# A two-layer adapter and expert kernel: other order of the first loads and products, and of the last group's down product

## Chip, cores and metric

The kernel runs on one core of a Trainium2 chip. The metric is the device time of one execution in microseconds. Five engines of the core appear below: TensorE (PE, with its weight loads as PEld), VectorE (DVE), ScalarE (ACT), GpSimd (POOL) and SyncE (SP), which issues the plain DMA transfers.

## What is computed

4096 tokens (128 sequences of 32) of width 256 pass two layers, each an adapter block (cond) with a residual expert block (ffn) behind it. Cut to its core:

```python
# layer 0
gate = x @ Wg + (x @ Ag[idx]) @ Bg[idx]          # likewise up; idx: one of 8 adapters for each sequence
h    = silu(gate) * up                            # width 1024
h    = h @ Wd + (h @ Ad[idx]) @ Bd[idx]
x    = x + sum over the top 2 of 8 experts of share * expert(h)
# layer 1
y    = x @ W.T + scaling * (x @ A[idx].T) @ Bm[idx].T
base_up, base_gate = y @ w_up.T, y @ w_gate.T     # width 704
mixed = sum over the token's two experts e of c_e * silu(base_up + lo_up_e) * (base_gate + lo_gate_e)
out   = mixed @ w_down.T + sum over e of (c_e * h_e) @ down_A[e].T @ down_B[e].T
x     = x + out
```

## The kernel before

**Numbers.** Every fp32 operand is split into a high part, rounded by a cast to the matrix format, and a low part, the rest. `mm3` (L102) makes a product of three matmuls: high weights by low data, low weights by high data, high by high. Its lines L105, L106 and L107 therefore carry nearly all matmuls of the trace. The cast is ScalarE's, the subtraction VectorE's or GpSimd's.

**Stages.** `program` (L1998) first has a block of its own in which SP loads three constants (`cf` with the expert numbers, the bf16 identity `ident`, the fp32 identity `ident_f`) and waits for them, L2015 to L2021. Then come `phase_1` (first adapter block and routing), `phase_2` (its experts, gathered tile by tile) and `phase_3` (layer 1). Phases 1 and 3 go over 8 groups of 512 tokens. The instructions of each engine stand in an order written out by hand; semaphores hold the engines together.

**The start, `phase_1`.** SP loads the first group's x, then the first piece of the packed weights `w0` (512 columns, the adapters), the adapter indices (`idx`, L381), the constants `ck` and `cb`, and then the ten other pieces of `w0` (L385): seven of 1152 columns (576 KB each), then 128, 448 and 136 KB. ScalarE makes the high parts with `split_weights` and `split_x` (L564, L569). VectorE begins at L769: it waits for `idx` and for the constants, makes `mask` (L771), then the low parts of piece 0, of x and of piece 1 (L653, L657), then masks and splits the adapter products. TensorE waits for `w_lo` and in `adapters` for `x_lo`, then makes the 12 matmuls of `adapters(0)`, and in `body` a `gate_up` (18 matmuls) for each of 8 blocks of the hidden width; block c needs the weight pieces up to c + 1. In the first group VectorE makes these pieces' low parts one block ahead of their use, and behind `hidden` of block 0 it runs `make_turner(0)` (L755), which waits for `ck_in` and copies `ident_f` into `turner`. The bf16 `ident` itself is first used in `phase_3`.

**The end, `phase_3`.** The hidden width 704 is six blocks, of which the last is half. For each block TensorE makes a `base` product, `first_slot` and `delta` (adapter products of the token's first and second expert), `down_a` twice (the adapter product of the first slot's part, `i` = 0, and of the mixed part, `i` = 1), and `down`, the product with `w_down`, in two halves `o` (together 12 matmuls of 256 columns a block). `down_b` closes a group: it needs `t_lo`, which VectorE and ScalarE make from the `down_a` sums (`mask_t`, `join_t`, `split_t`: L1845, L1849, L1738, L1853). VectorE's `add` (L1858) and the store follow. The groups are pipelined: `body(t, ...)` (L1626) mixes group t with what is left of group u = t - 1. In the last call, with `this` false, only the rest of group 7 is left, and it runs `delta(u, 5)`, `down_a(u, 3, 1)`, `down_a(u, 4, 0)`, `down_a(u, 5, 0)`, `down_a(u, 4, 1)`, `down_a(u, 5, 1)`, then all twelve half blocks of `down`, then `down_b`. `down_a(u, c, 1)` and `down(u, o, c)` wait for `mix_lo`, GpSimd's low part of the mixed block (L1953), which comes behind `delta`, ScalarE's silu, VectorE's products and mix, and ScalarE's cast.

Of the kernel before, what the change touches and what calls it, by code (L numbers as in the profile page):

```python
# [280 lines left out]
def phase_1(nc, A, big, signals):  # L281
# [11 lines left out]
    with ExitStack() as memory:  # L293
# [82 lines left out]
        with nc.Block() as block:  # L376
            @block.sync
            def _(sp):
                sp.dma_start(xraw[:, :, :], x_v[:, :, 0:G]).then_inc(x_in, 16)
                sp.dma_start(raw[:, cuts[0][0]:cuts[0][1]], A["w0"][:, cuts[0][0]:cuts[0][1]]).then_inc(raw_in[0], 16)  # L380
                sp.dma_start(idx, A["idx0"].partition_broadcast(P)).then_inc(idx_in, 16)  # L381
                sp.dma_start(ck[:, :], A["ck"]).then_inc(ck_in, 16)
                sp.dma_start(cb[:, :], A["cb"]).then_inc(ck_in, 16)
                for n, (a, b) in enumerate(cuts[1:]):
                    sp.dma_start(raw[:, a:b], A["w0"][:, a:b]).then_inc(raw_in[n + 1], 16)  # L385

                def store(t):
                    reach_then(sp, rows_taken, (t + 1) * SUB, sp_passed)
                    sp.dma_start(h_v[:, bass.ds(t * SUB, SUB), :], rows[:, :, :]).then_inc(stored, 16)

                def body(t, first, last):
                    if not last:
                        reach_then(sp, x_lo, t + 1, sp_passed)
                        sp.dma_start(xraw[:, :, :], x_v[:, :, bass.ds((t + 1) * G, G)]).then_inc(x_in, 16)
                    if first:
                        return
                    for j in range(PIECES):
                        n = (t - 1) * PIECES + j
                        reach_then(sp, piece_lo, n + 1, sp_passed)
                        sp.dma_start(stage[:, j % 2, :], A["wm"][:, bass.ds(n * PM, PM)]).then_inc(piece_in[j % 2], 16)  # L400
                        if j == 1:
                            store(t - 1)

                over_groups(sp, body)
                store(NG - 1)
                sp.wait_ge(stored, 16 * NG)

            @block.tensor
            def _(pe):
                def adapters(t):  # L410

                    pe.wait_ge(x_lo, t + 1)
                    reach(pe, lists_made, t)
                    for j in range(2):
                        if j == 1:
                            reach(pe, h_done, t * C0)
                        out = (pm, pair[1][0])[j]
                        for k in range(KD):
                            last = mm3(pe, out[:, :], w(W0_A + (j * KD + k) * P), x(k), k == 0, k == KD - 1)
                        last.then_inc(xa_done, 1)  # L420
# [73 lines left out]
                def body(t, first, last):  # L494
# [28 lines left out]
                        adapters(t + 1)  # L523
                    down(t, C0 - 1)

                pe.wait_ge(w_lo, 1)
                adapters(0)
                over_groups(pe, body)
                g = NG - 1
                adapted(g)  # L530
# [118 lines left out]
            def _(dve):  # L649
# [5 lines left out]
                def split_x(t):  # L655
                    dve.wait_ge(x_hi, t + 1)
                    nc.vector.tensor_tensor(xl[:, :, :], xraw[:, :, :], xh[:, :, :], ALU.subtract).then_inc(x_lo, 1)  # L657
# [96 lines left out]

                def make_turner(part):  # L755
                    if part == 0:
                        dve.wait_ge(ck_in, 32)
                        for k in range(KD):
                            nc.vector.tensor_copy(turner[:, k, 0:P], big["ident_f"][:, :]).then_inc(turner_made, 1)
                        nc.vector.memset(lists[:, :], 0.0).then_inc(lists_made, 1)  # L760
                        nc.vector.memset(upto[:, :], 0.0).then_inc(turner_made, 1)
                        nc.vector.tensor_copy(number[:, :], ck[:, CK_TOKEN:CK_TOKEN + SUB]).then_inc(number_made, 1)
                    else:
                        dve.wait_ge(w_lo, len(cuts))
                        for n, router in enumerate(parts(W0_WR, W0_WR + KD * E)):
                            nc.vector.tensor_copy(turner[:, :, P + n * E:P + (n + 1) * E],
                                                  router.rearrange("p (k e) -> p k e", e=E)).then_inc(turner_made, 1)

                dve.wait_ge(idx_in, 16)  # L769
                dve.wait_ge(big["cst_in"], 48)  # L770
                nc.vector.tensor_scalar(mask[:, :], idx, cf[:, 0:1], None, ALU.is_equal).then_inc(mask_made, 1)  # L771
                split_weights(0)
                split_x(0)
                split_weights(1)
                dve.wait_ge(mask_made, 1)
                mask_adapters(0)
# [651 lines left out]
def phase_3(nc, A, big, signals, head):  # L1428
# [3 lines left out]
    with ExitStack() as memory:  # L1432
# [78 lines left out]
        with nc.Block() as block:  # L1511
# [29 lines left out]
            def _(pe):  # L1541
# [78 lines left out]
                def down_b(t):  # L1620
# [2 lines left out]
                        last = mm3(pe, out(b), (tokens(th, b), tokens(tl, b)), w(W1_DB, D), False, True)  # L1623
                    last.then_inc(out_done, 1)

                def body(t, q, prev, this, more, ahead):  # L1626
                    g, u = t + 1, t - 1
                    if this:
                        base(t, 0, q)
                    if prev:  # L1630
                        delta(u, 5)
                    if this:
                        turn(t)
                    if prev:
                        down_a(u, 3, 1)
                        down_a(u, 4, 0)
                    if this:
                        spread(t, 1)
                        spread(t, 0)
                    if prev:  # L1640
                        down_a(u, 5, 0)
                    if this:
                        base(t, 1, q)
                    if prev:
                        down_a(u, 4, 1)
                    if this:
                        spread(t, 2)
                        first_slot(t, 0)
                        spread(t, 4)
                        first_slot(t, 1)  # L1650
                    if prev:
                        down_a(u, 5, 1)
                    if this:
                        spread(t, 3)
                    if prev:
                        down(u, 0, 0, this)
                        for c in range(1, C1):
                            down(u, 0, c, this)
                            down(u, 1, c - 1, this)
                    if this:  # L1660
                        delta(t, 0)
                    if prev:
                        down(u, 1, C1 - 1, this)
                    if this:
                        delta(t, 1)
                    if prev:
                        down_b(u)
                    if not this:
                        return
                    base(t, 2, q)  # L1670
                    if more:
                        head.turn_x(pe, g, added)
                    base(t, 3, q)
                    first_slot(t, 2)
                    if more:
                        head.adapters(pe, g)
                    down_a(t, 0, 0)
                    delta(t, 2)
                    first_slot(t, 3)
                    if more:  # L1680
                        head.project(pe, g)
                    delta(t, 3)
                    base(t, 4, q)
                    if more:
                        head.router(pe, g, 1 - q)
                    first_slot(t, 4)
                    if more:
                        head.turn_logits(pe, g)
                        head.lora_a(pe, g, 1 - q, 0)
                        head.lora_a(pe, g, 1 - q, 1)  # L1690
                    down_a(t, 1, 0)
                    delta(t, 4)
                    down_a(t, 0, 1)
                    base(t, 5, q)
                    down_a(t, 2, 0)
                    first_slot(t, 5)
                    down_a(t, 3, 0)
                    down_a(t, 1, 1)
                    down_a(t, 2, 1)

# [297 lines left out]
def program(nc, A):  # L1998
    with ExitStack() as ctx:
# [12 lines left out]
               "xh": m.sb("xh", [P, KD, G], F32R), "xl": m.sb("xl", [P, KD, G], F32R),  # L2012
               "cst_in": m.sem("cst_in"),
               **{n: m.sem(n) for n in ("sp_passed", "dve_passed", "pe_passed", "pool_passed", "act_passed")}}
        with nc.Block() as block:  # L2015
            @block.sync
            def _(sp):
                sp.dma_start(big["cf"][:, :], A["cf"]).then_inc(big["cst_in"], 16)
                sp.dma_start(big["ident"][:, :], A["ident"]).then_inc(big["cst_in"], 16)
                sp.dma_start(big["ident_f"][:, :], A["ident_f"]).then_inc(big["cst_in"], 16)  # L2020
                sp.wait_ge(big["cst_in"], 48)  # L2021
        with ExitStack() as experts:
            e = Mem(nc, experts, signals, "m")
            with nc.sbuf_tensor("w_raw", [P, W0_COLS], F32) as raw:
# [127 lines left out]
```

## Time and profile before

| | us |
|---|---|
| median of 3 runs | 1216.19 |
| lowest, highest | 1214.58, 1216.29 |
| profiled execution | 1217.12 |
| its span, first to last instruction | 1215.2 |
| PE busy in the span | 1143.1 (94%) |
| DVE, ACT, POOL busy | 700.6, 441.7, 435.3 |

The span is the time between the first and the last instruction that the profile shows; 1.9 us of the profiled execution lie outside. Times in the rows are us from the start of the span. A row of the timeline has start, duration, engine, line, operation, output and inputs, and in brackets the idle time ahead of it with what ended it. Matmul durations overlap: a stream's pace is the distance between two starts.

### The profile page before, as it was taken

The numbers are of one execution on the slowest core, as the hardware profiler recorded it, in microseconds if no ns is written. First come the engines' busy times: TensorE is split into PE (matmuls) and PEld (weight loads), VectorE is DVE, ScalarE is ACT, GpSimd is POOL, SyncE is SP. The second block draws the span as 40 slices with busy tenths as digits, with TensorE's granted clock in tenths as the row PEclk, the third lists the DMA queues.
The fourth block names the chain that finished last, engine by engine and source line by source line (L and its number), as shares of the span: only waits on it lengthen the run. The fifth ranks groups of instructions, "written<-read, shape, count | busy, mean of one in ns | idle before, by whom it ended". The sixth has DMA issues, their size and how long they took to land. (4 is left out here: it accounts for less than half of the span.)

```text
span 1215.2 us, 17746 instructions
## 1 busy us (share of the span) xinstructions
PE 1143.1 (94%) x5842; PEld 950.5 (78%) x5842; DVE 700.6 (58%) x1547; ACT 441.7 (36%) x874; POOL 435.3 (36%) x436
## 2 busy tenths in 40 slices
PE   5999999999999998389999879999999999999997
PEld 4877778787878786289998757878788888888876
DVE  4336353635363635566675656767676768675753
ACT  3332232232323231144453435344434344453421
POOL 0222232313131322086775434344434344432232
PEclk9999999999999999589999989999999999999999
DMA  5010101010110000165555321121212121201010
GB/s 214 1 32 23 46 9 48 5 48 10 43 31 22 14 23 5 37 188 149 153 164 144 96 72 48 35 70 35 71 35 69 35 69 31 74 18 35 1 35 18
DMA packets 52493, 68.56 MB, mean 56 GB/s; under 512 B 5840, under 2 KB 44496, under 8 KB 52432
## 3 DMA queue, kind: packets, MB, share of 16 engines
q1 hardware_dynamic: 45904, 49.94, 13.0%
q0 software_dynamic: 6528, 17.83, 5.6%
q8 instruction: 34, 0.56, 0.2%
q14 instruction: 27, 0.22, 0.1%
HBM read 45.74 MB, written 22.02 MB: 56 GB/s over the span
## 5 line engine op out<-in xcount | busy, mean ns | idle before, releaser
L825 POOL TENSOR_TENSOR p_hl<-p_s,p_hh 128x512 fp32r<-128x512 f32 x64 | 84.1, 1315 | 352.0 <-ACT p_hh L584 352.0
L675 DVE TENSOR_TENSOR p_s<-p_s,p_pair 128x512 f32<-128x512 f32 x64 | 44.0, 687 | 150.8 <-ACT p_s L579 149.7
L1953 POOL TENSOR_TENSOR p_cl<-p_s,p_ch 128x512 fp32r<-128x512 f32 (+1 forms) x48 | 67.9, 1416 | 159.7 <-ACT p_ch L1728 159.7
L579 ACT ACTIVATE p_s<-p_pair 128x512 f32<-128x512 f32 x64 | 38.3, 599 | 233.7 <-PE p_pair L107 233.7
L1826 DVE TENSOR_TENSOR p_s<-p_s,p_pair 128x512 f32<-128x512 f32 (+1 forms) x96 | 65.3, 685 | 87.1 <-ACT p_s L1723 84.0
L1953 POOL TENSOR_TENSOR p_ml<-p_mx,p_mh 128x512 fp32r<-128x512 f32 (+1 forms) x48 | 66.1, 1380 | 101.1 <-ACT p_mh L1733 101.0
L105 PE MATMUL p_pair<-w_xl,w_wh 128*128 128x512 f32 x256 | 102.2, 399 | 0.0
L106 PE MATMUL p_pair<-w_xh,w_wl 128*128 128x512 f32 x256 | 101.3, 396 | 0.0
L107 PE MATMUL p_pair<-w_xh,w_wh 128*128 128x512 f32 x256 | 101.1, 395 | 0.0
L1403 POOL DMA_INDIRECT p_xg<-h,w_tile_tokens x72 | 71.5, 993 | 76.6 <-POOLq L376 36.3
L1723 ACT ACTIVATE p_s<-p_pair 128x512 f32<-128x512 f32 (+1 forms) x96 | 57.2, 596 | 99.6 <-PE p_pair L107 98.0
L1088 POOL DMA_INDIRECT w_xraw<-y,w_h_places x64 | 66.8, 1044 | 58.2 <-DVE w_h_xc L1040 36.4
L1833 DVE TENSOR_TENSOR p_s<-p_s,p_wv 128x512 f32<-128x512 f32 x96 | 80.3, 850 | 4.0 <-ACT p_wv L1716 1.6
L105 PE MATMUL p_pair<-p_ul,w_wh 128*128 128x512 f32 x192 | 76.3, 397 | 3.5 <-DVE p_s L1826 3.5
L106 PE MATMUL p_pair<-p_uh,w_wl 128*128 128x512 f32 x192 | 75.9, 395 | 0.0
L107 PE MATMUL p_pair<-p_uh,w_wh 128*128 128x512 f32 x192 | 75.9, 395 | 0.0
L107 PEld LDWEIGHTS p_pair<-w_xh,w_wh 128*128 128x128 f32 x256 | 48.1, 188 | 11.6
L105 PEld LDWEIGHTS p_pair<-w_xl,w_wh 128*128 128x128 f32 x256 | 48.3, 189 | 10.6
L106 PEld LDWEIGHTS p_pair<-w_xh,w_wl 128*128 128x128 f32 x256 | 48.2, 188 | 10.4
L105 PE MATMUL p_pg<-m_ml,w_xh 128*128 x144 | 53.3, 370 | 1.8 <-issue 1.0
L105 PE MATMUL w_pf<-w_wl,p_mh 128*128 128x256 f32 x192 | 53.8, 280 | 0.0
L107 PE MATMUL w_pf<-w_wh,p_mh 128*128 128x256 f32 x192 | 53.8, 280 | 0.0
(350 smaller groups left out, 3284.2 us busy)
## 6 DMA issues: line engine op xcount, KB each, us to landing
y<-p_yb SPq DMA_DIRECT2D x72, 128.0 KB, 2.2
p_stage<-w SPq DMA_DIRECT2D x36, 121.5 KB, 2.8
w_xraw<-xT SPq DMA_DIRECT2D x8, 512.0 KB, 3.8
h<-p_rows SPq DMA_DIRECT2D x8, 512.0 KB, 3.2
w_h_xc<-x SPq DMA_DIRECT2D x8, 512.0 KB, 4.7
x<-w_h_xc SPq DMA_DIRECT2D x8, 512.0 KB, 3.0
p_yo<-x SPq DMA_DIRECT2D x8, 512.0 KB, 3.9
out<-p_yo SPq DMA_DIRECT2D x8, 512.0 KB, 2.9
```

The lines of the kernel that those rows point to most:

```text
L105: pe.matmul(out, wh, xl, start=start, stop=False, skip_group_check=True)
L106: pe.matmul(out, wl, xh, start=False, stop=False, skip_group_check=True)
L107: return pe.matmul(out, wh, xh, start=False, stop=stop, skip_group_check=True)
L579: nc.scalar.activation(s[:, c % 2, :], pair[c % 2][0][:, :], ACT.Silu).then_inc(s_done, 1)
L675: nc.vector.tensor_tensor(s[:, c % 2, :], s[:, c % 2, :], pair[c % 2][1][:, :], ALU.mult).then_inc(h_done, 1)
L825: nc.gpsimd.tensor_tensor(hl[:, c % RING, :], s[:, c % 2, :], hh[:, c % RING, :], ALU.subtract).then_inc(h_lo, 1)
L1088: pool.indirect_dma_start(self.yg[:, b, k, :], None, self.A["y"][0:tiles * P, :], bass.IndirectOffsetOnAxis(ap=self.places[:, at:at + 1], ...
L1403: nc.gpsimd.indirect_dma_start(xg[:, n % RX, :], None, A["h"], bass.IndirectOffsetOnAxis(ap=big["tile_tokens"][:, n:n + 1], axis=0)).then_ ...
L1723: nc.scalar.activation(s[r(c), c % 2, i, :], up_gate(c)[0], ACT.Silu).then_inc((s0_done, s1_done)[i], 1)
L1826: V.tensor_tensor(sv, sv, up_gate(c)[1], ALU.mult).then_inc((m0_done, m1_done)[i], 1)
L1833: V.tensor_tensor(sv, sv, wv[r(c), q, i, :], ALU.mult).then_inc((c0_done, c1_done)[i], 1)
L1953: nc.gpsimd.tensor_tensor(out, a, b, ALU.subtract).then_inc(sem, 1)
```

## The change

The block of its own for the constants goes away. Its three loads are put among the first loads of `phase_1`: `cf` behind `idx`; `ck`, `cb` and `ident_f` behind the second piece of the weights; `ident` behind the last piece. `ident_f` and `ident` count on `ck_in`, so `make_turner(0)` waits for 64 instead of 32. VectorE makes the low parts of piece 0 and of x ahead of the mask. TensorE makes the 12 matmuls of the first group's adapters by kind: four of high weights by high x as soon as `x_hi` is there, four of low weights behind `w_lo`, four of low x behind `x_lo`.

In `phase_3` the last group's `down` of block 0 is moved into the second last call of `body`, ahead of `down_a(t, 1, 1)`, and the last call becomes `closing(u)`, in which the blocks of `down` stand between the `down_a` products.

```diff
-                sp.dma_start(ck[:, :], A["ck"]).then_inc(ck_in, 16)
-                sp.dma_start(cb[:, :], A["cb"]).then_inc(ck_in, 16)
+                sp.dma_start(big["cf"][:, :], A["cf"]).then_inc(big["cst_in"], 16)
                 for n, (a, b) in enumerate(cuts[1:]):
                     sp.dma_start(raw[:, a:b], A["w0"][:, a:b]).then_inc(raw_in[n + 1], 16)
+                    if n == 0:
+                        sp.dma_start(ck[:, :], A["ck"]).then_inc(ck_in, 16)
+                        sp.dma_start(cb[:, :], A["cb"]).then_inc(ck_in, 16)
+                        sp.dma_start(big["ident_f"][:, :], A["ident_f"]).then_inc(ck_in, 16)
+                sp.dma_start(big["ident"][:, :], A["ident"]).then_inc(ck_in, 16)
...
+                pe.wait_ge(x_hi, 1)
+                both = [(j, k, (pm, pair[1][0])[j], w(W0_A + (j * KD + k) * P)) for j in range(2) for k in range(KD)]
+                for j, k, out, (first_hi, _) in both:
+                    pe.matmul(out[:, :], first_hi, xh[:, k, :], start=k == 0, stop=False, skip_group_check=True)
                 pe.wait_ge(w_lo, 1)
-                adapters(0)
+                for j, k, out, (_, first_lo) in both:
+                    pe.matmul(out[:, :], first_lo, xh[:, k, :], start=False, stop=False, skip_group_check=True)
+                pe.wait_ge(x_lo, 1)
+                for j, k, out, (first_hi, _) in both:
+                    last = pe.matmul(out[:, :], first_hi, xl[:, k, :], start=False, stop=k == KD - 1, skip_group_check=True)
+                    if k == KD - 1:
+                        last.then_inc(xa_done, 1)
...
-                        dve.wait_ge(ck_in, 32)
+                        dve.wait_ge(ck_in, 64)
...
-                dve.wait_ge(idx_in, 16)
-                dve.wait_ge(big["cst_in"], 48)
-                nc.vector.tensor_scalar(mask[:, :], idx, cf[:, 0:1], None, ALU.is_equal).then_inc(mask_made, 1)
                 split_weights(0)
                 split_x(0)
+                dve.wait_ge(idx_in, 16)
+                dve.wait_ge(big["cst_in"], 16)
+                nc.vector.tensor_scalar(mask[:, :], idx, cf[:, 0:1], None, ALU.is_equal).then_inc(mask_made, 1)
                 split_weights(1)
...
+                def down_whole(u, c):
+                    down(u, 0, c, False)
+                    down(u, 1, c, False)
+
+                def closing(u):
+                    delta(u, 5)
+                    down_whole(u, 1)
+                    down_a(u, 3, 1)
+                    down_whole(u, 2)
+                    down_a(u, 4, 0)
+                    down_whole(u, 3)
+                    down_a(u, 5, 0)
+                    down_a(u, 4, 1)
+                    down_whole(u, 4)
+                    down_a(u, 5, 1)
+                    down_whole(u, 5)
+                    down_b(u)
+
                 def body(t, q, prev, this, more, ahead):
                     g, u = t + 1, t - 1
+                    if not this:
+                        return closing(u)
...
                     down_a(t, 3, 0)
+                    if not more:
+                        down_whole(t, 0)
                     down_a(t, 1, 1)
                     down_a(t, 2, 1)
...
-        with nc.Block() as block:
-            @block.sync
-            def _(sp):
-                sp.dma_start(big["cf"][:, :], A["cf"]).then_inc(big["cst_in"], 16)
-                sp.dma_start(big["ident"][:, :], A["ident"]).then_inc(big["cst_in"], 16)
-                sp.dma_start(big["ident_f"][:, :], A["ident_f"]).then_inc(big["cst_in"], 16)
-                sp.wait_ge(big["cst_in"], 48)
```

## Rows read from the trace of the kernel before

**Rows 1.** Page, busy tenths of TensorE in 40 slices of the span.

```profile
PE   5999999999999998389999879999999999999997
```

**Rows 2.** Timeline, SP's DMA issues at the start; the last row groups ten.

```profile
0.75 0.39 SPq L2018 DMA_DIRECT2D w_cf<-cf  x1
...
4.08 0.38 SPq L379 DMA_DIRECT2D w_xraw<-xT  x1
...
6.44 5.61 SPq L385 DMA_DIRECT2D w_raw<-w  x10
```

**Rows 3.** DMA view, single issues at the start: KB, then us from issue to landing.

```profile
w_ident<-ident SPq DMA_DIRECT2D x1, 32.0 KB, 2.1
...
w_raw<-w SPq DMA_DIRECT2D x1, 576.0 KB, 6.2
...
w_raw<-w SPq DMA_DIRECT2D x1, 136.0 KB, 11.5
```

**Rows 4.** Timeline, engines in the first 26 us.

```profile
9.22 1.04 ACT L569 CAST w_xh<-w_xraw 128x1024 fp32r<-128x1024 f32 x1
10.79 0.29 DVE L771 TENSOR_SCALAR p_mask<-p_rows,w_cf 128x128 bf16<-128x128 int32 x1 [10.79 <-DMA p_rows<-idx]
...
12.96 0.77 PE L105 MATMUL p_pm<-w_xl,w_wh 128*128 128x512 f32 x1 [12.96 <-DVE w_xl L657]
...
13.87 1.36 DVE L653 TENSOR_TENSOR w_wl<-w_raw,w_wh 128x1152 fp32r<-128x1152 f32 x1 [1.06 <-ACT w_wh L564]
...
16.49 0.40 PE L107 MATMUL p_pair<-w_xh,w_wh 128*128 128x512 f32 x1
...
17.43 0.39 PE L105 MATMUL p_pair<-w_xl,w_wh 128*128 128x512 f32 x1
...
20.07 1.36 DVE L653 TENSOR_TENSOR w_wl<-w_raw,w_wh 128x1152 fp32r<-128x1152 f32 x1 [0.37 <-ACT w_wh L564]
...
21.63 0.40 PE L105 MATMUL p_pair<-w_xl,w_wh 128*128 128x512 f32 x1
...
22.46 0.69 DVE L675 TENSOR_TENSOR p_s<-p_s,p_pair 128x512 f32<-128x512 f32 x1 [1.03 <-ACT p_s L579]
...
23.69 1.35 DVE L653 TENSOR_TENSOR w_wl<-w_raw,w_wh 128x1152 fp32r<-128x1152 f32 x1
...
25.84 0.39 PE L105 MATMUL p_pair<-w_xl,w_wh 128*128 128x512 f32 x1
```

**Rows 5.** Timeline, engines in the last 25 us.

```profile
1192.76 0.40 PE L105 MATMUL p_pa<-p_ml,w_wh 128*128 128x512 f32 x1
...
1195.60 3.00 POOL L1953 TENSOR_TENSOR p_ml<-p_mx,p_mh 128x512 fp32r<-128x512 f32 x2 [2.09 <-ACT p_mh L1733]
...
1197.43 0.78 PE L105 MATMUL p_pa<-p_ml,w_wh 128*128 128x512 f32 x1 [2.41 <-POOL p_ml L1953]
...
1200.38 0.69 DVE L1845 TENSOR_TENSOR p_ta<-p_pa,p_mk 128x512 f32<-128x512 f32 x1 [3.41 <-PE p_pa L107]
...
1202.48 0.69 DVE L1853 TENSOR_TENSOR w_h_xal<-w_h_xam,w_h_xah 128x512 fp32r<-128x512 f32 x1 [0.69 <-ACT w_h_xah L1738]
...
1204.02 0.28 PE L105 MATMUL w_pf<-w_wl,p_mh 128*128 128x256 f32 x1
...
1208.96 0.28 PE L105 MATMUL w_pf<-w_wl,w_h_xah 128*128 128x256 f32 x1
...
1210.61 1.22 DVE L1858 TENSOR_TENSOR p_yo<-p_yo,w_pf 128x1024 f32<-128x1024 f32 x1 [7.43 <-PE w_pf L107]
```

**Rows 6.** Timeline, TensorE behind idle gaps elsewhere in the span.

```profile
724.31 0.33 PE L926 MATMUL w_pf<-w_ident_f,w_h_xc 128*128 128x128 f32 x1 [3.11 <-DVE w_h_xc L1040]
...
756.47 0.50 PE L105 MATMUL p_pa<-p_cl,w_wh 128*128 128x512 f32 x1 [1.88 <-POOL p_cl L1953]
...
757.36 0.63 PE L105 MATMUL p_pa<-p_ml,w_wh 128*128 128x512 f32 x1
...
1176.27 0.50 PE L105 MATMUL p_pair<-p_ul,w_wh 128*128 128x512 f32 x1 [1.41 <-DVE p_s L1826]
```

## What I expect of the time, and why

> **What bounds the kernel now.** I read the page first: its row of TensorE's busy slices stands at nine tenths or more almost everywhere, and the first slice at five [rows 1]. The last slice hides a gap that only the timeline shows, since a slice is 30 us. The change touches only these two ends, so the rest, bound by TensorE's own order, is taken as a block that moves with them. The second view is the timeline of the first 45 us, with the landing times of the DMA view beside it; the third is the timeline of the last 25 us; the fourth is the rows of TensorE's idle gaps, for the clock.
>
> At the start, SP issues the constants' block from 0.75, and the load of x only at 4.08, after that block's end: 3.33 us later [rows 2]. ScalarE has x split at 9.22 + 1.04 = 10.26. VectorE could go on then, but its first instruction is the mask, which waits for the index load until 10.79; the low parts follow it, and TensorE, whose first product uses the low part of x, starts at 12.96 [rows 4]. From there TensorE is the path: `gate_up` of block 0 at 17.43, block 1 at 21.63, block 2 at 25.84, 18 matmuls of 0.233 us each [rows 4].
>
> At the end, TensorE runs dry for 2.41 us until 1197.43, because `down_a(5)` and `down_a(4)` of the mixed part wait for the mix splits that GpSimd makes from 1195.60 on, while all 72 matmuls of the down product, which could have filled the time, stand behind them in the order [rows 5]. When TensorE resumes, its clock is at 1.2 GHz: the first matmuls take 0.78 us. VectorE's last addition starts at 1210.61, when the matmuls are done.
>
> **The change at the start, part by part.** Without the constants' block the x load goes out at about 0.75 and everything that hangs on SP's order moves by 3.33 us: x is split at 6.93. The mask now stands behind two splits, so the low part of the first weights is made at once after ScalarE's cast (it needs 0.7 us and lies under the cast of x). The products of high parts need neither of the low parts: TensorE starts at 6.93 plus the 0.15 us by which it followed its releaser before, 7.1, which is 5.85 us earlier than 12.96. The 12 adapter matmuls are the same 12 in another order, four of each kind; the low part of x is ready near 8.2, the last four need it near 10.6, so the order has no wait in it. If the clock rises as long after the start as before (12.96 to 16.49, rows 4), the matmuls end and block 0 could start at 11.6.
>
> The other bound of block 0 is the second weight piece, which landed at 6.44 + 6.2 = 12.64 [rows 2, 3]; its two splits were done at 13.87 + 1.36 = 15.23, hidden then. Moved by 3.33 that is 11.9; it stands now behind one small load (the first constants) in place of two larger ones, which may give up to 0.7 back: 11.2 to 11.9. The mask has to be made ahead of this piece's low split; its index load landed at 10.73, now 7.4, so it costs its own 0.3 us in VectorE's idle time. Block 0 therefore starts between 11.6 and 11.9. Behind it VectorE has two masks, two low parts and the third piece's split before block 1; that chain was done at 21.43, 0.2 us ahead of need, and now starts when VectorE leaves the second piece, so I give it 0.2 us: block 1 at 16.0, block 2 ready to run at 20.2. Up to here the gain is 25.84 - 20.2 = 5.6 us.
>
> Then a new wait. `make_turner(0)` waits for `ck_in` at 64 instead of 32, and the fourth load of these is the bf16 identity, which SP now issues last, behind all eleven weight pieces. Before, `make_turner(0)` came after `hidden` of block 0, at 22.46 + 0.69 = 23.15, and waited for nothing [rows 4]; now VectorE is there at about 17.3. The last weight piece (136 KB), the tenth of the issues that end at 6.44 + 5.61 = 12.05 and so issued near 11.6, landed 11.5 us later, at 23.1, though the identity alone, on an empty queue, took 2.1 us [rows 2, 3]. So the queue sets the landing. Moved by 3.33 the last piece lands at 19.75; the first constants and the fp32 identity (17 and 64 KB) are now ahead of it and the identity (32 KB) behind it, 113 KB more. From the landing of the second piece, 12.64, to that of the last, 4168 KB came in 10.4 us, 400 KB a us: 0.28 us for the 113 KB, and I add an estimated 0.2 for their short rows: 20.2. Bounds: 18.2, if the slowest of the 16 queues is less late than before, and 21.3, which is the new issue time (about 9.8) plus 11.5. I take 20.2, nearest to the shifted row. Queued behind the wait on VectorE are the turner's copies (23.15 to 23.69, 0.55 us), the fourth piece's low split (1.35 us), and with it block 2 on TensorE: 20.2 + 0.05 + 0.55 + 1.35 + 0.05 = 22.2, against 20.2. TensorE waits 2.0 us, and of the 5.6 us 3.6 are left. At the bounds it is 5.6 (no wait: the identity by 18.2) and 2.5. What follows on VectorE (2.05 us of work a block against TensorE's 4.2) catches up within a block.
>
> A rule speaks against this part. The Trainium skill, "DMA: Bandwidth & Descriptors", section Queues, rings and completion order, states that each DMA engine takes a row's descriptors in ring order, while completions across engines need not come in issue order. By the first half the identity cannot pass the weights and the wait above is due; a reading by the second half alone, with the 2.1 us of the identity on an empty queue, would give no wait and 5.6 us. The row of the last piece bears out the first.
>
> **The change at the end.** One `down_whole` is 12 matmuls of 256 columns. From 1204.02 to 1208.96 there are 42 of them: 0.118 us each, 1.41 us a block [rows 5]. The first is put in front of `down_a(1, 1)`, ahead of `delta(5)`, and so delays that by 1.41 us; its successor started at 1192.76, now 1194.17. The chain behind `delta` (silu, the product, the mix, ScalarE's cast, GpSimd's splits) moves with it: the two mix splits, 1195.60 to 1198.60, become 1197.01 to 1200.0. TensorE meanwhile has, from 1194.17, in the new order: down block 1 (1.41), `down_a(3,1)` (0.70), block 2, `down_a(4,0)`, block 3, `down_a(5,0)` and then `down_a(4,1)`: 1200.5 against a split done by about 1198.5. Then `down_a(4,1)` 0.70, block 4 1.41, `down_a(5,1)` at 1202.6 against 1200.0. No wait, and no fall of the clock there. `down_a(5,1)` ends at 1203.5. From the end of that matmul to the end of VectorE's last split it was 1200.38 to 1202.48 + 0.69 = 1203.17, 2.8 us [rows 5]; before this lay under the down product, now only block 5 (1.41) covers it. So `down_b` waits until 1206.4 instead of starting at 1204.7, an idle gap of 1.5 us. From `down_b` to VectorE's addition it was 1208.96 to 1210.61, 1.65 us, and a first matmul after a gap takes 0.1 more: 1208.1. Gain 2.5 us. The bounds are 1.4, if the clock falls over the last 12 matmuls (they would take 0.213 each), and 4.1, if the four steps of 2.8 us had no gap to make, which nothing supports. The addition and the store behind it stay as they are.
>
> **Clock.** A stall is dearer if it takes the clock down. Gaps of 1.88 and 2.41 us were followed by the lower level, one of 3.11 us and one of 1.41 us were not [rows 5, 6]. After the 1.88 us the matmul at 757.36 already took 0.63 us instead of 0.40. At the lower level the eight matmuls from 12.96 to 16.49 came 0.44 us apart instead of 0.233 [rows 4]: 1.6 us for a fall that lasts as long. So the two new gaps (2.0 and 1.5 us) may each cost up to 1.6 or 1.1 us, and gaps in the middle may gain or lose their fall when the schedule moves: the three times of before lie 1.7 us apart, about one such fall.
>
> **Rivals.**
> (a) The forecast: a wait for the identity of about 2 us without a fall. Start 3.6, end 2.5: 6.1 us.
> (b) The same with a fall of the clock in one of the new gaps: 6.1 - 1.6 = 4.5 us.
> (c) The identity lands before VectorE needs it, by 18.2: 5.6 + 2.5 = 8.1 us. For it: it landed in 2.1 us on an empty queue. Against: the last piece's 11.5 us.
> (d) The start brings less than half: the first loads of a program pay something that the constants' block paid before, or the identity is as late as 23.8 (from then on the start gains nothing). Some 2.5 us stay: 1213.7.
> (e) Slower: the wait for the identity eats everything. Place: block 2 of the first group. It decides from a landing at 26.3 (20.2 + 6.1), and slower by over 0.2% from 28.7: then 1218.6 or more. Against: the last load of that stretch, the second x, is of 512 KB, and only if that too went first and the queue were slower than before could it be so late.
> That the change doesn't do what it says I leave out: the orders are written out.
>
> **How the numbers follow.** The profiled execution took 1217.12 us, with a span of 1215.2; 1.9 us lie around it and stay. Its span would become 1209.1. The median of the shown runs is 1216.19, and I take the same 6.1 us from that: 1210.1. Cases: (a) 1210.1, 0.42; (b) 1211.7, 0.23; (c) 1208.1, 0.17; (d) 1212.7 to 1214.5, 0.15, half of it within 0.2%; (e) 0.03. The range 1207.4 to 1213.0 takes (a), (b), (c) with 0.7 us on the fast side for a fall in the middle that goes away, and part of (d). A measurement of this kernel tells about 0.2%, 2.4 us, from no change: faster 0.89, same 0.08, slower 0.03.
>
> **What would show it.** In the changed kernel's profile: the x load issued near 0.75; the first matmul at 7.1; block 0 near 11.7, block 1 near 16.0; VectorE idle ahead of the turner's copy with the identity's load as the releaser, until 20.2; block 2 of TensorE near 22.2; no idle ahead of `down_a(4,1)` at the end, one of 1.5 us ahead of `down_b`, and the last addition 2.5 us nearer. I am wrong if the identity lands by 18 (then more is gained), if the first matmul comes clearly after 7.5, or if TensorE waits in the closing order for a mix split.

## The result, and the profile after

The changed kernel takes 1210.62 us, the median of 7 runs (1208.9 to 1212.69), against 1215.03 us for the kernel before in 7 runs on the same chip (1213.95 to 1216.36). The ratio is 0.9963, 95% interval 0.9951 to 0.9974: 4.5 us less, 3.2 to 5.9. Gains here and below are worked out from this ratio; they differ by up to 0.5 us from the differences of the medians. The profiled execution took 1210.45 us with a span of 1208.6, against 1217.12 and 1215.2.

The page's row of TensorE's busy slices for the changed kernel has a 7 in place of the first 5 of [rows 1]; three digits in the middle differ by one:

```profile
PE   7999999999999998399999789999999999999997
```

The timeline of its first 23 us: start, duration, engine, line, operation and tiles, count, and in brackets the idle time ahead with what ended it. It answers to [rows 2] and [rows 4]:

```profile
0.75 0.43 SPq L379 DMA_DIRECT2D w_xraw<-xT  x1
...
7.03 1.22 PE L533 MATMUL p_pm<-w_xh,w_wh 128*128 128x512 f32 x2 [7.03 <-ACT w_xh L583]
...
8.15 0.28 DVE L787 TENSOR_SCALAR p_mask<-p_rows,w_cf 128x128 bf16<-128x128 int32 x1
...
9.62 0.45 SPq L389 DMA_DIRECT2D w_ident<-ident  x1
...
12.05 0.39 PE L105 MATMUL p_pair<-w_xl,w_wh 128*128 128x512 f32 x1
...
16.24 0.47 PE L105 MATMUL p_pair<-w_xl,w_wh 128*128 128x512 f32 x1
...
19.97 0.36 DVE L773 CAST p_turner<-w_ident_f 128x128 fp32r<-128x128 f32 x2 [2.21 <-DMA w_ident<-ident]
20.60 1.35 DVE L667 TENSOR_TENSOR w_wl<-w_raw,w_wh 128x1152 fp32r<-128x1152 f32 x1
22.01 0.50 PE L105 MATMUL p_pair<-w_xl,w_wh 128*128 128x512 f32 x1 [1.33 <-DVE w_wl L667]
```

The load of x goes out 3.33 us earlier, the first product starts 5.93 us earlier, and the mask waits for nothing. Then the identity's load holds VectorE for 2.21 us, and behind it TensorE for 1.33. Block 2 starts at 22.01 instead of 25.84: of the 5.93 us, 3.83 are left. The view of the identity's tile gives its way from issue to landing, 10.3 us; in the constants' block, with one load ahead of it, it had been 2.1 [rows 3]:

```profile
L389 SPq DMA_DIRECT2D w_ident<-ident x1: 445/445/445, 9.6 to 9.6; - x1
...
DMA to landing us min/median/max: 10.3/10.3/10.3
```

The timeline of the last 16 us answers to [rows 5]:

```profile
1196.39 0.40 PE L105 MATMUL p_pa<-p_ml,w_wh 128*128 128x512 f32 x1
...
1201.50 0.69 DVE L1889 TENSOR_TENSOR w_h_xal<-w_h_xam,w_h_xah 128x512 fp32r<-128x512 f32 x1 [0.68 <-ACT w_h_xah L1774]
1202.25 0.39 PE L105 MATMUL w_pf<-w_wl,w_h_xah 128*128 128x256 f32 x1 [1.48 <-DVE w_h_xal L1889]
...
1203.98 1.22 DVE L1894 TENSOR_TENSOR p_yo<-p_yo,w_pf 128x1024 f32<-128x1024 f32 x1 [1.79 <-PE w_pf L107]
```

The adapter product of block 4's mix, `down_a(4, 1)` (1196.39), has no idle time ahead and matmuls of 0.40 us; before, it came behind 2.41 us of idle time, with matmuls of 0.78 and then 0.63 us. `down_b` (1202.25) now waits 1.48 us for the last split.

### The profile page after: what moved, and what is told of

The parts are those of the page before. It is cut to its first block and busy times, and to the rows that moved or that the text cites. A ratio compares the mean times of both kernels' runs of the same rounds, so it can differ in the third digit from the quotient of the medians.

```text
span 1208.6 us, 17733 instructions
## 1 busy us (share of the span) xinstructions
PE 1142.2 (95%) x5842; PEld 949.9 (79%) x5842; DVE 701.8 (58%) x1547; ACT 441.5 (37%) x874; POOL 435.4 (36%) x436
## 5 line engine op out<-in xcount | busy, mean ns | idle before, releaser
L106 PE MATMUL w_pf<-w_wh,p_ml 128*128 128x256 f32 x192 | 53.6, 279 | 0.0
```

Source lines behind the costliest of these rows:

```text
L106: pe.matmul(out, wl, xh, start=False, stop=False, skip_group_check=True)
```

## The experiments

**How the profiles are compared.** I cut each span at two short gaps of TensorE that all these kernels have: the one of 1.49 us at about 475 us, ahead of a `list_pairs` product of phase 1 (L491 of the kernel before), and the one of 1.41 us near 1176. The first stage holds the whole start, the last stage the whole end, and the code between them is the same in all kernels.

### Each part alone

The start alone is the changed kernel without its end:

```diff
-                def down_whole(u, c):
...
-                def closing(u):
...
-                    if not this:
-                        return closing(u)
-                    if not more:
-                        down_whole(t, 0)
```

> The start part of the change alone; the last group's order is that of the kernel before. In the profile of the changed kernel block 2 of the first group starts 3.83 us earlier than before (22.01 against 25.84), and nothing later in the first phase should take that back. Theory one (the two ends add up, and what the medians lack against the two profiled spans is clock falls of the one profiled execution of before): 3.8 us faster, ratio 0.9969, within about 0.7 us. Theory two (the changed start gives something back in the middle, by gaps that now fall badly for the clock): less than 2.5 us. At the end its profile should show the old gap of 2.4 us ahead of the mixed products.

Measured: 1213.06 us against 1216.3 before on this chip, ratio 0.9975 (0.9966 to 0.9984), 3.0 us less (1.9 to 4.1). This lies between the two theories' ranges, 3.1 to 4.5 and less than 2.5, and its interval touches both. The rows of its timeline that count, the start of block 2 and the old gap near the end:

```profile
22.08 0.50 PE L105 MATMUL p_pair<-w_xl,w_wh 128*128 128x512 f32 x1 [1.85 <-DVE w_wl L667]
...
1191.58 0.63 PE L105 MATMUL p_pa<-p_ml,w_wh 128*128 128x512 f32 x1 [2.41 <-POOL p_ml L1967]
```

The end alone is the kernel before with those same lines added:

> The closing order alone; the start is that of the kernel before. The term for the end was read from one execution in which the clock fell in the old gap of 2.4 us; without that fall the six products behind it and the first down products would have been about 1.6 us shorter. Theory one (the fall comes only in part of the executions): the median gains between 0.9 (never a fall) and 2.5 us (always), most likely 1.2 to 1.8, ratio 0.9985 to 0.999. Theory two (the whole 2.5 us is idle time that goes away): 2.5 us, ratio 0.998. In the profile a gap of 1.5 us ahead of the last product and none ahead of the mixed ones.

Measured: 1214.54 us, ratio 0.9983 (0.9974 to 0.9992), 2.1 us less. The interval, 1.0 to 3.2, holds the numbers of both theories, so the time alone does not decide between them. The end of its timeline has the same two steps as the changed kernel's:

```profile
1205.28 0.39 PE L105 MATMUL w_pf<-w_wl,w_h_xah 128*128 128x256 f32 x1 [1.48 <-DVE w_h_xal L1875]
...
1207.01 1.22 DVE L1880 TENSOR_TENSOR p_yo<-p_yo,w_pf 128x1024 f32<-128x1024 f32 x1 [1.79 <-PE w_pf L107]
```

Each part gains by itself, and 3.0 + 2.1 = 5.1 us lies inside the interval of the whole, 3.2 to 5.9. So no loss of one part to the other shows here. Of the 1.0 us that 5.1 lacks from the forecast's 6.1, 0.6 are missing from the start when it is alone and 0.4 from the end.

### Taking the two new waits away

The identity is issued right behind its fp32 twin, ahead of the other weight pieces:

```diff
                         sp.dma_start(big["ident_f"][:, :], A["ident_f"]).then_inc(ck_in, 16)
-                sp.dma_start(big["ident"][:, :], A["ident"]).then_inc(ck_in, 16)
+                        sp.dma_start(big["ident"][:, :], A["ident"]).then_inc(ck_in, 16)
```

> The changed kernel with the bf16 identity issued right behind the fp32 one, ahead of the other nine weight pieces, instead of last. Theory one (block 2 of the first group waits for that load through the turner's wait on VectorE): the load lands near 9.5, VectorE makes the turner at 17.8, block 2 starts at 20.5 instead of 22.01, TensorE without a gap, 1.4 us less than the changed kernel, some 5.9 us less than before. Rival (the fourth weight piece's split is late by its own landing or by ScalarE): block 2 still near 22, no gain over the changed kernel.

Measured: 1209.22 us, ratio 0.9946 (0.9932 to 0.996), 6.6 us under the kernel before (4.9 to 8.3; 5.9 had been expected). The changed kernel itself was not timed on this chip. Its timeline:

```profile
17.73 0.35 DVE L773 CAST p_turner<-w_ident_f 128x128 fp32r<-128x128 f32 x2
...
20.48 0.39 PE L105 MATMUL p_pair<-w_xl,w_wh 128*128 128x512 f32 x1
```

and the tile of the identity:

```profile
L389 SPq DMA_DIRECT2D w_ident<-ident x1: 433/433/433, 4.6 to 4.6; - x1
...
DMA to landing us min/median/max: 4.6/4.6/4.6
```

It lands at 9.2 instead of 19.9, no wait shows on VectorE ahead of the turner, and block 2 starts with no gap, 1.53 us before that of the changed kernel. The wait for the identity is a wait in the queue: the load is the same, only its place differs.

It is also a wait by count and not by need. `turner` is a copy of `ident_f`, and the tile view of `ident` in the changed kernel has its first reader at 700.8 us:

```profile
L1560 PE MATMUL w_pf<-w_ident,w_h_c x32: 219/219/314, 700.8 to 1136.0; 128*22 128x128 bf16 x32
```

VectorE stands still for it from 17.76 on only because both loads count on `ck_in` and the wait is for 64. A semaphore of its own for `ident` should therefore take the wait away with the load left in the last place; that was not run.

At the end, `down_a(5,1)` is put ahead of block 4 of `down`, so that two blocks cover VectorE's last steps instead of one:

```diff
                     down_a(u, 4, 1)
-                    down_whole(u, 4)
                     down_a(u, 5, 1)
+                    down_whole(u, 4)
                     down_whole(u, 5)
```

> The changed kernel with the last mixed adapter product moved ahead of down block 4, so that two down blocks (2.8 us) instead of one lie over the chain that makes the low part for the closing product (2.8 us). Theory one (that chain, not work of TensorE, sets the start of the closing product): its gap of 1.5 us shrinks to 0.2, 1.3 us less than the changed kernel, some 5.8 us less than before. Rival (the mixed block's low part from GpSimd comes too late for the earlier place, 1196.0 against 1197.1 needed): the gap moves ahead of the mixed product and nothing is gained.

Measured: 1208.79 us, ratio 0.9941 (0.9928 to 0.9955), 7.2 us under the kernel before (5.5 to 8.8; 5.8 had been expected). The end of its timeline:

```profile
1199.87 0.69 DVE L1889 TENSOR_TENSOR w_h_xal<-w_h_xam,w_h_xah 128x512 fp32r<-128x512 f32 x1 [0.69 <-ACT w_h_xah L1774]
1200.61 0.39 PE L105 MATMUL w_pf<-w_wl,w_h_xah 128*128 128x256 f32 x1
...
1202.35 1.22 DVE L1894 TENSOR_TENSOR p_yo<-p_yo,w_pf 128x1024 f32<-128x1024 f32 x1 [1.79 <-PE w_pf L107]
```

The gap of 1.48 us is gone, and the last stage takes 35.01 us instead of 36.37. Both edits together:

> The changed kernel with the identity issued early and with the last mixed adapter product ahead of down block 4, both edits that had taken a gap away each. Theory: they lie at the two ends and add up. Profile: no gap at block 2 (start near 20.5) and one of 0.2 to 0.3 us ahead of the closing product; 2.9 us less than the changed kernel measured on the same chip, about 8 us less than before, ratio 0.9934. Rival: a clock fall takes one of them back, ratio 0.995.

On another chip (1215.17 before) this takes 1207.81 us, ratio 0.9942 (0.9928 to 0.9955, which holds the theory's 0.9934 and the rival's 0.995), 7.0 us less, and the changed kernel, run again beside it, 1211.25 us, ratio 0.997 (0.9958 to 0.9982), 3.65 us less:

> The changed kernel as it is, for a comparison on the same chip with the others. From its first timing 4.5 us less than before (3.2 to 5.9); from the start part alone (3.0) and the end part alone (2.1), if these add up, 5.1; from the profiled ends (3.8 and 2.5), 6.3. Theory one (sum of parts, the rest is scatter of clock falls in the middle): 4.5 to 6.3, ratio 0.995 to 0.9963. Theory two (start and end together lose something that neither loses alone): below 4.

That is below 4, the mark of theory two, but its interval, 2.2 to 5.1 us, reaches into theory one's range, so it doesn't decide between them. The two edits bring 1211.25 - 1207.81 = 3.4 us over the changed kernel. By the stages it is 1.5 us at the start (471.82 in this profile against 473.32, the mean of the five profiles with the changed start in the table below; 471.32 with the identity early alone) and 1.4 us at the end (34.99 against 36.36). No other version has short stages at both ends; by its time it is not told from the version with the last edit alone (0.9942 against 0.9941, on two chips). Its two places:

```profile
21.06 0.39 PE L105 MATMUL p_pair<-w_xl,w_wh 128*128 128x512 f32 x1
...
1198.93 0.39 PE L105 MATMUL w_pf<-w_wl,w_h_xah 128*128 128x256 f32 x1
...
1200.65 1.22 DVE L1894 TENSOR_TENSOR p_yo<-p_yo,w_pf 128x1024 f32<-128x1024 f32 x1 [1.77 <-PE w_pf L107]
```

Block 2 comes without a wait, but at 21.06 and not near 20.5: the first products stayed at their slow rate for 6.1 us here and for 5.3 us with the identity early alone.

### What the order of the products is worth

The changed kernel with its loads alone: the mask ahead of the splits again and the first products in the old order.

```diff
-                pe.wait_ge(x_hi, 1)
...
                 pe.wait_ge(w_lo, 1)
...
+                adapters(0)
...
-                split_weights(0)
-                split_x(0)
                 dve.wait_ge(idx_in, 16)
                 dve.wait_ge(big["cst_in"], 16)
                 nc.vector.tensor_scalar(mask[:, :], idx, cf[:, 0:1], None, ALU.is_equal).then_inc(mask_made, 1)
+                split_weights(0)
+                split_x(0)
```

> The changed kernel with the mask ahead of the first splits again and the first adapter products in the old order (low x first), so of the start only the moved loads are left. Theory (the wait for the identity sets block 2, so the order of the products is hidden by it): first matmul near 9.1 instead of 7.03, block 0 near 13.8 instead of 12.05, but block 2 at 22.0 to 22.4, so at most 0.4 us more than the changed kernel. Rival (the order of the products is worth its 2 us): block 2 near 24 and 1.7 us more.

Measured: 1210.95 us, ratio 0.9963 (0.9949 to 0.9977), the same as the changed kernel within the intervals. Its timeline:

```profile
9.47 0.77 PE L105 MATMUL p_pm<-w_xl,w_wh 128*128 128x512 f32 x1 [9.47 <-DVE w_xl L661]
...
20.20 0.36 DVE L763 CAST p_turner<-w_ident_f 128x128 fp32r<-128x128 f32 x2
...
22.95 0.39 PE L105 MATMUL p_pair<-w_xl,w_wh 128*128 128x512 f32 x1
```

The first matmul is 2.44 us later than in the changed kernel, block 2 only 0.94 (between the theory's 0.4 at most and the rival's 2), and VectorE no longer waits ahead of the turner. So most of what the new orders win at the first product is eaten by the wait for the identity. If so, the orders must be worth more once that wait is gone. The same undo in the version with both edits:

> The kernel with both further edits, but with the mask ahead of the first splits and the old order of the first products. Here no wait for the identity hides the order. Theory: block 2 at 22.2 instead of 20.5, 1.7 us more than the kernel with both edits. Rival (the order is worth nothing anywhere, since the second weight piece sets block 0): block 2 at 20.5 to 20.8, no difference.

Measured: 1209.77 us, ratio 0.9959 (0.9945 to 0.9972), 2.0 us above the version with the new orders. Its timeline:

```profile
9.62 0.76 PE L105 MATMUL p_pm<-w_xl,w_wh 128*128 128x512 f32 x1 [9.62 <-DVE w_xl L661]
...
22.57 0.39 PE L105 MATMUL p_pair<-w_xl,w_wh 128*128 128x512 f32 x1
```

Block 2 is 1.51 us later than the 21.06 of the version with both edits, of 2.54 us at the first matmul; the rest is the slow rate of the first products, which here lasted 3.8 us and there 6.1.

### The same two kernels profiled again

The start's term rested on one profile of each kernel, so I took more: three of the kernel before and one more of the changed one.

> The kernel before, one more profile, to see how much of its ends and of its middle is scatter. The two profiled ends gave 6.3 us (start 3.8, end 2.5), the timings of the whole change 3.6 and 4.5. Stages: up to TensorE's first wait after the first phase's groups (476.62 in the first profile, 472.9 in those of the change), from there to the wait in the third phase's last group but one (699.65 in all; 697.4 to 701.2 in the other profiles), and the rest (38.93 before, 36.35 with the change). Theory one (the ends are what the profiles show, the middle scatters with where the clock falls): first stage 476.5 to 477.3, last 38.9, with the lower clock behind the gap of 2.4 us, middle anywhere between 697 and 701. Theory two (the first profile had unusually long ends): first stage below 476, or a last stage of 37.3 without the fall.

> The kernel before again, for the same reading: by theory one first stage 476.5 to 477.3, last 38.9, middle between 697 and 701; by theory two a shorter end or start in one of these profiles.

> The kernel before a third time, for the same reading and with the same numbers as the two others.

> The changed kernel again, for the same reading: by theory one first stage 472.9, last 36.35, middle between 697 and 701, with or without a fall of the clock behind the gap of 3.1 us near 718; by theory two a start or an end that is longer than in its two profiles so far.

They took 1216.49, 1215.91 and 1214.9 us, and 1210.37 us. Two of the three first stages of before are under 476 us, as theory two has it, and one is just at the edge of theory one. The first products in the timelines of the three profiles of before, the first of them also with the mask and the gap near the end; they answer to [rows 4] and [rows 5]:

```profile
9.36 0.29 DVE L771 TENSOR_SCALAR p_mask<-p_rows,w_cf 128x128 bf16<-128x128 int32 x1 [9.36 <-DMA p_rows<-idx]
...
11.60 0.77 PE L105 MATMUL p_pm<-w_xl,w_wh 128*128 128x512 f32 x1 [11.60 <-DVE w_xl L657]
...
1196.96 0.80 PE L105 MATMUL p_pa<-p_ml,w_wh 128*128 128x512 f32 x1 [2.41 <-POOL p_ml L1953]
```

```profile
12.24 0.76 PE L105 MATMUL p_pm<-w_xl,w_wh 128*128 128x512 f32 x1 [12.24 <-DVE w_xl L657]
```

```profile
11.95 0.77 PE L105 MATMUL p_pm<-w_xl,w_wh 128*128 128x512 f32 x1 [11.95 <-DVE w_xl L657]
```

And the changed kernel's new profile:

```profile
20.28 0.36 DVE L773 CAST p_turner<-w_ident_f 128x128 fp32r<-128x128 f32 x2 [2.94 <-DMA w_ident<-ident]
...
22.32 0.50 PE L105 MATMUL p_pair<-w_xl,w_wh 128*128 128x512 f32 x1 [2.03 <-DVE w_wl L667]
...
24.02 0.63 PE L105 MATMUL p_pair<-w_xl,w_wh 128*128 128x512 f32 x1
```

Three profiles of the parts have one of the two starts as well. The end alone has the old start, and its block 2 is the latest of all:

```profile
26.45 0.39 PE L105 MATMUL p_pair<-w_xl,w_wh 128*128 128x512 f32 x1
```

The stages, in us (worked out from the timelines, the last one from the span, which the profile shows to 0.1):

| profile | first stage | middle | last stage | first matmul | block 2 |
|---|---|---|---|---|---|
| before, as shown | 476.62 | 699.65 | 38.93 | 12.96 | 25.84 |
| before, second | 475.56 | 700.26 | 38.78 | 11.60 | 24.80 |
| before, third | 475.77 | 699.47 | 38.86 | 12.24 | 24.95 |
| before, fourth | 476.48 | 697.96 | 38.66 | 11.95 | 25.74 |
| changed, as shown | 472.92 | 699.31 | 36.37 | 7.03 | 22.01 |
| changed, second | 472.86 | 698.41 | 36.33 | 6.96 | 21.99 |
| changed, third | 474.83 | 697.36 | 36.41 | 7.07 | 22.32 |
| end alone (old start, new end) | 477.23 | 698.03 | 36.34 | 12.54 | 26.45 |
| start alone (new start, old end) | 473.02 | 697.40 | 38.88 | 6.82 | 22.08 |
| changed with `down_a(5,1)` ahead (new start) | 472.98 | 699.01 | 35.01 | 6.75 | 22.06 |

By the means of the five profiles with the old start and the five with the new one, the first stage gains 476.33 - 473.32 = 3.0 us; by the five with the old end and the four with the new one, the last gains 38.82 - 36.36 = 2.5 us. Together this is 5.5; the two parts gave 3.0 and 2.1 when timed. From block 2 on, the first stage takes 450.7 to 450.9 us in nine of the ten profiles, old start or new, so the start gains what block 2 gains.

Two things make the start's term smaller than the first pair of profiles has it (3.7 us by the first stage). First, block 2 of the old start scatters from 24.80 to 26.45, and the first profile, with 25.84, lies above the mean. Its mask waits for the index load, until 10.79 there and 9.36 to 10.38 in the other four; in the fourth profile and that of the end alone the first products stay at the slow rate longer, so that block 2 comes late there too. On the mean block 2 comes at 25.56 in the old start and at 22.09 in the new one, which scatters by only 0.3 us: 3.5 us. Second, in one of the five profiles with the new start the clock falls behind the new gap. It is the third of the changed kernel. Its stretches from 22 us (columns: stretch, its length, busy time and count of PE, PEld, DVE, ACT and POOL, granted clock, DMA share, GB/s):

```profile
22.00:23.60 1.60, 1.28 (x6) 1.05 (x6) 1.60 (x3) 0.48 (x1) 1.41 (x1) 0.99 0.00 0
23.60:27.00 3.40, 3.40 (x9) 2.67 (x8) 1.03 (x1) 0.00 (x0) 0.00 (x0) 0.50 0.00 0
```

and the second of them in the first profile of the changed kernel:

```profile
23.60:27.00 3.40, 3.40 (x16) 2.73 (x15) 0.81 (x1) 0.50 (x2) 0.00 (x0) 1.00 0.00 0
```

A granted clock of 0.50, the 1.2 GHz level, and 9 matmuls in the time of 16. The first stage is 474.83 us there, 1.9 more than in the changed kernel's other two: 0.3 come from the later block 2, and 1.6 from the fall (452.5 us from block 2 on, against 450.9). The five gaps are 1.33, 1.48, 1.77, 1.85 and 2.03 us long, and only the one with the longest gap has the fall.

## Why the prediction came out as it did

The forecast of 1210.1 us was 0.5 us off the changed kernel's median of 1210.62, and the sign was right. The gain was forecast at 6.1 us, from a median of 1216.19 that lay 1.2 us above the 1215.03 of the runs beside the changed kernel; it was measured at 4.5 (3.2 to 5.9) and 3.65 (2.2 to 5.1), and the stages give 5.5. So 6.1 lies above both intervals, and that the time was met is in part luck: the base was high. Of the two terms of the sum, the one that was too large is that of the start. By the prediction's steps:

- **The x load and the first product.** Forecast 0.75 and 7.1; 0.75 and 7.03. That the order of loads carries the first product with it held.
- **Block 0 at 11.6 to 11.9, block 1 at 16.0.** They came at 12.05 and 16.24. The rate of the first matmuls rose 4.8 us after the first one, not 3.5 as before. It cost nothing, since the wait behind it covered it: in the second profile block 0 was at 11.50 and block 2 at 21.99 all the same.
- **The wait for the identity.** Landing forecast 20.2, VectorE's copy at 19.97; block 2 forecast 22.2, seen at 22.01; TensorE's wait 2.0 forecast, 1.33 to 2.03 seen. Rival (c), an early landing and 8.1 us, hung on this step, and so it fell. The Trainium skill, "DMA: Bandwidth & Descriptors", section Queues, rings and completion order, has each engine take its descriptors in ring order; the trace agrees, with 10.3 us to landing from the last place, and 4.6 from an early one for the same 32 KB.
- **The start's term, 3.6 us.** This is the step that was mis-sized. Its end point was right (22.2 forecast, 22.09 on the mean); its starting point, 25.84, was one profiled execution, and the mean of five with this start is 25.56. It measured 3.0 us by stages and by the timed part alone. Of the missing 0.6 us, 0.3 are that starting point and 0.3 the fall of the clock in one profile of five; such a fall cost 1.6 us, the price that the prediction had set for it. The earlier landing gave 0.1 back, and about as much is lost behind block 2.
- **The end.** 2.5 us forecast: 2.5 by stages, 2.1 timed. No wait in the closing order, an idle gap of 1.5 ahead of `down_b`: 1.48. The clock stayed up behind the gap. The lower level behind the old gap of 2.41 us is part of this gain and no accident of one execution: all five profiles that have that gap show slow first matmuls behind it.
- **Rival (b), a fall of the clock in a new gap, 4.5 us.** It happened in one profile of five, at the start, and behind none of the new gaps at the end. The timed 4.5 us is its number, but as a fall that comes in one execution of five it explains only 0.3 us on the mean.
- **Rivals (d) and (e).** The first loads lost nothing by going first, and the identity stayed far from 26.3.

**What stays open.** The two timings of the whole, 4.5 and 3.65 us, lie below the 5.5 of the stages, the second with its whole interval. The middle, whose code is the same, scatters by more than that: 697.4 to 700.3 us in the table. One place of it seems to move with the start. Behind the gap of 3.1 us near 718 [rows 6] the clock fell in five of the nine profiles of kernels with the new start, and in none of the five with the old one. The row of the changed kernel's timeline behind that gap:

```profile
718.99 1.97 PE L940 MATMUL w_pf<-w_ident_f,w_h_xc 128*128 128x128 f32 x8 [3.10 <-DVE w_h_xc L1054]
```

These eight matmuls took 1.09 us in the profiles without the fall. Where it fell there, it did not fall at the gap of 1.88 us of [rows 6], and in the other nine profiles it fell at that one. The two stretches in the kernel before:

```profile
714.00:726.00 12.00, 8.11 (x38) 6.11 (x38) 7.53 (x11) 6.28 (x13) 4.66 (x5) 1.00 0.07 22
750.00:765.00 15.00, 13.12 (x52) 9.88 (x51) 7.60 (x25) 8.17 (x14) 6.22 (x5) 0.89 0.07 19
```

and in the changed kernel:

```profile
714.00:726.00 12.00, 8.90 (x32) 7.09 (x31) 5.10 (x7) 3.04 (x6) 6.99 (x8) 0.72 0.47 134
750.00:765.00 15.00, 13.13 (x59) 9.99 (x58) 8.69 (x20) 9.37 (x16) 5.29 (x4) 1.00 0.01 2
```

The stage between the two gaps took 35.00 us instead of 32.16, the one from the second to the gap near 1176 418.24 instead of 419.80: 1.3 us lost together. This does not explain the low timings, though: in the three profiles of the changed kernel the part ahead of this gap is 1.7 us shorter on the mean than in the four of before (245.7 against 247.4 us), so that the middle as a whole is 1.0 us shorter there (698.4 against 699.3). Why the timings of the whole lie below the stages is not shown. Nor is why the fall changes its place, or whether the new start is what does it.

## What to carry to other kernels

When a block of small loads is taken from the front of a queue and spread behind large ones, ask of each piece who waits for it first, for its data or only by a shared count, and put it ahead of that wait: one load of 32 KB in the last place, which nobody reads before 700 us, cost 1.5 to 2.0 us of this start and hid most of what the reordered products had won. Before products are put between a split and its user, count what covers the last chain of small steps: one block was 1.5 us short, two were enough. A term that begins at a time from one profile should be read from all the profiles that share that part, above all where a DMA landing or the first products set that time: the start's gain is 2.6 us by the four profiles of before and the three of the changed kernel, 3.0 with the three of the parts.

## What the runs showed that I had not expected

- The first products' slow rate ends at no fixed time after the first one: 3.1 to 5.6 us in the four profiles of before, 3.0 to 4.8 us in the three of the changed kernel, up to 6.1 in the version with both edits. The profile's granted clock reads 1.00 in these stretches, though a pace of 0.43 us from matmul to matmul is that of the stretches where it reads 0.50; so the slow start is read from the pace alone.
- A longer gap is not a surer fall of the clock. Behind 2.41 us it fell in five profiles of five, behind 3.1 us in none of four of the kernel before and in all three of the changed one, behind the new gaps of 1.33 to 2.03 us in one of five.
- The index load, behind the same loads, landed at times that let the mask start at 9.36 to 10.79 us in the kernel before, 1.4 us apart: about as much as the new gap at the end.
